# Twelve of twenty position units fetched by broadcast DMA instead of spread by TensorE

## The diff under test

The positions ix of a batch element (80 x 256, f32) are stored to a DRAM buffer. Twelve of the 20 units are then fetched from it by DMA: 4 KB of positions are copied to each of the 128 partitions of one of six SBUF buffers, and ScalarE makes its two Relu passes there, in place, the first with the row number as its bias. The other eight units go on as before, through TensorE's spread and VectorE's clip, with one PSUM spread tile and two SBUF buffers of their own; their three-part positions are loaded to SBUF by eight small DMAs per batch element in place of three. The banks that come free give a second gather bank and a second expert bank. The split is 12 and 8 in every batch element (before: 10 and 10 in the first two, 13 and 7 after).

```diff
-EARLY_DIRECT = (1, 3, 5, 7, 9, 11, 13, 15, 17, 19)
-DIRECT = (1, 4, 7, 10, 13, 16, 19)
-CB = 4
+DIRECT = (1, 4, 6, 9, 11, 14, 16, 19)
+RAMPED = tuple(u for u in range(UNITS) if u not in DIRECT)
+CD = 2
+CR = 6
...
-    "spread": tuple(range(0, 20)), "relu": tuple(range(0, 20)), "ramp": tuple(range(0, 20)),
-    "cap": tuple(u + 0.75 for u in range(0, 20)),
+    "spread": tuple(u - 0.75 for u in DIRECT), "bound": DIRECT,
+    "fetch": tuple(u - 5 for u in RAMPED), "relu": RAMPED, "cap": tuple(u + 0.75 for u in RAMPED),
...
-    "load": -40, "positions": -13.5, "head_weights": 32.5, "load_stream": 33, "store": 91.25,
+    "load": -40, "store_ix": -6, "positions": -4, "head_weights": 33.25, "load_stream": 33.5, "store": 91.25,
...
-        spread_ps = [ps(f"spread_ps{i}", GH * Q) for i in range(2)]
-        gather_ps = ps("gather_ps", 2 * Q)
-        expert_ps = ps("expert_ps", EJ * OUT_D)
+        spread_ps = ps("spread_ps", GH * Q)
+        gather_ps = [ps(f"gather_ps{i}", 2 * Q) for i in range(2)]
+        expert_ps = [ps(f"expert_ps{i}", EJ * OUT_D) for i in range(2)]
...
+        def clip_free(eng, b, u):
+
+            kind, buffers = (DIRECT, CD) if u in DIRECT else (RAMPED, CR)
+            if place(b, u) >= buffers:
+                before, which = divmod(place(b, u) - buffers, len(kind))
+                eng.wait_ge(gather_full, UNITS * before + kind[which] + 1)
...
+            def store_ix(b):
+
+                sp.wait_ge(ix_done, b.n + 1)
+                if b.has(2):
+                    sp.wait_ge(gather_full, UNITS * (b.n - 1))
+                sp.dma_start(bass.AP(units_ix.tensor, b.par * UNITS * GH * Q, [[Q, HALF], [HALF * Q, UNITS // 2], [1, Q]]),
+                             ix[:, :]).then_inc(ix_stored[b.par], 16)
+
+            def fetch(b, u):
+
+                if u == RAMPED[0]:
+                    sp.wait_ge(ix_stored[b.par], 16 * (b.pair + 1))
+                clip_free(sp, b, u)
+                sp.dma_start(clip_of(b, u), bass.AP(units_ix.tensor, (b.par * UNITS + u) * GH * Q, [[0, P], [1, GH * Q]])
+                             ).then_inc(fetched[place(b, u) % CR], 16)
...
             def relu(b, u):
 
-                act.wait_ge(spread_full, UNITS * b.n + u + 1)
-                if b.has(1) or u >= CB:
-                    act.wait_ge(gather_full, UNITS * b.n + u + 1 - CB)
-                nc.scalar.activation(clip[:, u % CB, :], spread_ps[u % 2][:, :], ACT.Relu, bias=1.0, scale=-1.0
+                act.wait_ge(fetched[place(b, u) % CR], 16 * (place(b, u) // CR + 1))
+                nc.scalar.activation(clip_of(b, u), clip_of(b, u), ACT.Relu, bias=rowc(R_RAMP), scale=-1.0
                                      ).then_inc(relu_done, 1)
...
-            def unit(b, u):
-
-                dve.wait_ge(spread_full, UNITS * b.n + u + 1)
-                if b.has(1) or u >= CB:
-                    dve.wait_ge(gather_full, UNITS * b.n + u + 1 - CB)
-                nc.vector.tensor_scalar(clip[:, u % CB, :], spread_ps[u % 2][:, :], 0.0, 1.0, ALU.max, ALU.min
-                                        ).then_inc(direct_done, 1)
+            def bound(b, u):
+
+                dve.wait_ge(spread_full, place(b, u) + 1)
+                clip_free(dve, b, u)
+                nc.vector.tensor_scalar(clip_of(b, u), spread_ps[:, :], 0.0, 1.0, ALU.max, ALU.min).then_inc(bound_done, 1)
...
-                if u % 2 == 0 and (b.has(1) or u >= 2):
-                    pe.wait_ge(gathered_done, UNITS // 2 * b.n + u // 2)
+                pair = UNITS // 2 * b.n + u // 2
+                if u % 2 == 0 and pair >= 2:
+                    pe.wait_ge(gathered_done, pair - 1)
```

More of the change, by code:

```diff
@@ L47 @@
 ROWS = HALF * NK
-ONE = 3 * ROWS
+DIRECT = (1, 4, 6, 9, 11, 14, 16, 19)
+RAMPED = tuple(u for u in range(UNITS) if u not in DIRECT)
+ND, NR = len(DIRECT), len(RAMPED)
+SPREAD = GH * ND
+ONE = 3 * SPREAD
 REP = P // H
 QR = Q // REP
-STARTING = (0, 1)
-EARLY_DIRECT = (1, 3, 5, 7, 9, 11, 13, 15, 17, 19)
-DIRECT = (1, 4, 7, 10, 13, 16, 19)
-CB = 4
+CD = 2
+CR = 6
 VB = 4
@@ L66 @@
 C_ROW = C_SCORE + 2 * REP * 32
-C_IOTA = C_ROW + 8
-C_ALL = C_IOTA + NE
-R_SCALE, R_SHIFT, R_ONE, R_LESS, R_POW, R_EPS = range(6)
+C_ALL = C_ROW + 8
+R_SCALE, R_SHIFT, R_ONE, R_LESS, R_POW, R_EPS, R_RAMP = range(7)
 S_LOC, S_ONES = 0, Q
 S_ALL = S_ONES + P
[L76 to L82, removed]
 def constants():
@@ L106, in constants @@
     s[:, R_EPS] = EPS
-    c[:, C_IOTA:C_IOTA + NE] = np.arange(NE)
+    s[:, R_RAMP] = row
     setup = np.ones((P, S_ALL), np.float32)
@@ L110, in constants @@
     setup[:, S_LOC:S_LOC + Q] = live[:, None] * ((row // 2 % NK + LEFT)[:, None] + np.arange(Q)[None, :])
-    spread = np.zeros((P, ROWS, P), np.float32)
-    for s in range(ROWS):
-        spread[[s, ROWS + s, 2 * ROWS + s], s, :S2 + 1] = 1
+    spread = np.zeros((P, SPREAD, P), np.float32)
+    for s in range(SPREAD):
+        spread[3 * s:3 * s + 3, s, :S2 + 1] = 1
         spread[ONE, s, :S2 + 1] = 1 - np.arange(S2 + 1)
@@ L283, in flat @@
             return a.rearrange("p a b -> p (a b)")
-        spread_ps = [ps(f"spread_ps{i}", GH * Q) for i in range(2)]
-        gather_ps = ps("gather_ps", 2 * Q)
-        expert_ps = ps("expert_ps", EJ * OUT_D)
+        spread_ps = ps("spread_ps", GH * Q)
+        gather_ps = [ps(f"gather_ps{i}", 2 * Q) for i in range(2)]
+        expert_ps = [ps(f"expert_ps{i}", EJ * OUT_D) for i in range(2)]
         misc = [ps(f"misc{i}", 512) for i in range(2)]
-        free_ps = [spread_ps[0][:, 0:512], spread_ps[0][:, 512:1024], spread_ps[1][:, 0:512]]
+        job_banks = [expert_ps[0][:, :], expert_ps[1][:, :], spread_ps[:, 0:512], spread_ps[:, 512:1024]]
         cons = sb("cons", [P, C_ALL])
-        spread = sb("spread", [P, ROWS, P], BF16)
+        spread = sb("spread", [P, SPREAD, P], BF16)
         weigh = sb("weigh", [P, HG, P], BF16)
@@ L340, in program @@
         ix = below
[L341 to L347, removed]
+        ix_parts = sb("ix_parts", [POS, 3, Q], BF16)
+        ix_hi, ix_mid, ix_lo = (ix_parts[:, n, :] for n in range(3))
+        pos = [sb(f"pos{i}", [P, Q], BF16) for i in range(2)]
+        units_ix = nc.dram_tensor("units_ix", (2, UNITS * GH * Q), F32, kind="Internal").ap()
+        clip_d = sb("clip_d", [P, CD, GH * Q])
+        clip_r = sb("clip_r", [P, CR, GH * Q])
         gathered = [sb(f"gathered{i}", [P, UNITS, Q]) for i in range(2)]
@@ L420, in program @@
         pr_loaded = sem("pr_loaded")
+        ix_stored = [sem(f"ix_stored{i}") for i in range(2)]
+        fetched = [sem(f"fetched{i}") for i in range(CR)]
         (pr_begun, table_done, keep_done, setup_mm, setup_v, setup_done, pos_begun, wq_upper_done, wq_split, we_upper_done,
@@ L458, in program, with place, clip_of, job_bank @@
         nS, nV = len(S_JOBS), len(V_JOBS)
[L460 to L466, removed]
+        def place(b, u):
+            return ND * b.n + DIRECT.index(u) if u in DIRECT else NR * b.n + RAMPED.index(u)
+        def clip_of(b, u):
+            return clip_d[:, place(b, u) % CD, :] if u in DIRECT else clip_r[:, place(b, u) % CR, :]
+        def clip_free(eng, b, u):
[3 more added lines that the diff above has]
+                eng.wait_ge(gather_full, UNITS * before + kind[which] + 1)
+        def job_bank(b, j):
+            return j % (len(expert_ps) if gathers(b) else len(job_banks))
         def job_ps(b, j):
-            at = 0 if gathers(b) else j % (1 + len(free_ps))
-            return expert_ps[:, :] if at == 0 else free_ps[at - 1]
+            return job_banks[job_bank(b, j)]
+        def last_job(b, bank):
+            return max(j for j in range(JOBS) if job_bank(b, j) == bank)
         def job_out(eng, b, j):
@@ L524, in positions @@
                 if b.has(2):
[L525 to L528, removed]
-                                 ).then_inc(pos_loaded[b.par], 16)
+                    sp.wait_ge(spread_full, ND * (b.n - 1))
+                sp.wait_ge(ix_hi_done, b.n + 1)
+                sp.wait_ge(ix_mid_done, b.n + 1)
+                sp.wait_ge(ix_lo_done, b.n + 1)
+                for n, u in enumerate(DIRECT):
+                    k, g = u // HG, u % HG
+                    first = UNITS // 2 * GH * (g % 2) + 2 * k + g // 2
+                    sp.dma_start(pos[b.par][3 * GH * n:3 * GH * (n + 1), :],
+                                 ix_parts[first:first + UNITS // 2 * (GH - 1) + 1:UNITS // 2, :, :]
+                                 ).then_inc(pos_loaded[b.par], 16)
+            def store_ix(b):
[10 more added lines that the diff above has]
+                             ).then_inc(fetched[place(b, u) % CR], 16)
             def head_weights(b):
@@ L563, in _ @@
                     head_weights(b)
+                for b, _ in due("store_ix", s):
+                    store_ix(b)
+                for b, n in due("fetch", s):
+                    fetch(b, RAMPED[n])
                 for b, _ in due("positions", s):
@@ L620, in times_q @@
                     pool.wait_ge(q_done, HP * (b.n + 1))
```

(101 more changed lines are left out.)

47 lines of the change are left out of this document (22 added, 25 removed).

## The computation

```python
Qp = q @ Wq.T + bq                     # q: layernorm of x, 256 rows per batch element
off = Qp @ Woff.T + boff               # 16 heads x 5 positions per row
loc_x = mod(ref + off + loc, lens)     # where to look among the 120 context rows
ix = ((loc_x / 119 * 2) * 120 - 1) / 2
x0 = floor(ix); dx = ix - x0           # linear interpolation between two rows
sk = 0.5 * ((1 - dx) * Kh[x0] + dx * Kh[x0 + 1])   # 0 outside the range
sv = 0.5 * ((1 - dx) * Vh[x0] + dx * Vh[x0 + 1])
attn = softmax(Qh * sk / sqrt(16))     # over the 5 positions
x = x + (attn * sv) @ Wo.T + bo
x = x + top2_experts(layernorm(x))
```

## Baseline

| profiled execution | before |
|---|---|
| its own time, and span of the slowest core | 477.05 us, 475.2 us |
| TensorE matmul busy | 398.7 us (84%) |
| VectorE busy | 334.3 us (70%) |
| ScalarE busy | 294.8 us (62%) |
| GpSimd busy | 265.4 us (56%) |
| hardware DMA queue | 15.47 MB, 11.0% of 16 engines' span |
| chain that ended last, by engine | TensorE 50%, issue 17%, VectorE 16%, ScalarE 10% |
| loads of 256 KB of x, issue to landing (median) | 3.1 us |

### Profiler output for the unedited kernel

The page is one execution under the profiler, slowest core; times in us unless marked ns, Lnnn a source line. Parts: engine busy times, 40 slices in busy tenths (PEclk is TensorE's granted clock), DMA queues, the critical chain, the costliest instruction groups (busy, mean ns, idle before and its releaser), DMA issues.

```text
span 475.2 us, 11035 instructions; the slowest of 8 cores (467.9 to 475.2 us)
## 1 busy us (share of the span) xinstructions
PE 398.7 (84%) x3440; PEld 253.5 (53%) x3440; DVE 334.3 (70%) x663; ACT 294.8 (62%) x427; POOL 265.4 (56%) x229
## 2 busy tenths in 40 slices
PE   1567879889778969989998899989988998789785
PEld 1344446445345536556566567545655564556553
DVE  1576865975976856778875968687566758879743
ACT  0349799988699548767859596958684782201110
POOL 2116664556846654559736946687368638327223
PEclk9989899999899989999999999999999999997988
DMA  7940010010020000200120002000200000010000
GB/s 179 329 126 1 5 41 2 19 59 1 8 72 0 2 2 16 61 3 1 34 67 1 3 6 63 2 2 3 63 3 24 8 26 3 7 48 23 2 22 22
DMA packets 16029, 16.16 MB, mean 34 GB/s; under 512 B 5230, under 2 KB 14862, under 8 KB 15718
## 3 DMA queue, kind: packets, MB, share of 16 engines
q1 hardware_dynamic: 15974, 15.47, 11.0%
HBM read 11.40 MB, written 2.10 MB: 28 GB/s over the span
## 4 chain that ended last, share of the span: by engine, by line
PE 50%; issue 17%; DVE 16%; ACT 10%; POOL 2%; DMA 2%; SPq 1%; DVEq 1%; ACTq 0%; POOLq 0%
PE expert_ps L1459 10%; PE gather_ps L1302 10%; PE spread_ps L1286 10%; ACT clip L685 4%; PE spread_ps L1459 4%; PE misc L1353 3%; DVE clip L856 3%; PE misc L1396 3%; ACT clip L692 3%; DVE prod_v L985 2%; PE misc L1412 2%; PE expert_ps L1454 2%; PE misc L1323 2%; PE misc L1339 2%; DMA bq_il_sb<-in_bq_il 2%
## 5 line engine op out<-in xcount | busy, mean ns | idle before, releaser
L624 POOL TENSOR_TENSOR prod_k<-gathered,q_il 128x512 f32<-128x512 f32 x80 | 105.8, 1329 | 77.6 <-ACT gathered L699 53.5
L685 ACT ACTIVATE clip<-spread_ps 128x1024 f32<-128x1024 f32 x98 | 100.7, 1027 | 32.8 <-PE spread_ps L1286 32.2
L1286 PE MATMUL spread_ps<-pos,spread 128*128 128x256 bf16 x640 | 96.1, 276 | 17.4 <-DVE clip L856 12.6
L692 ACT ACTIVATE clip<-clip 128x1024 f32<-128x1024 f32 x98 | 104.4, 1065 | 3.2
L1302 PE MATMUL gather_ps<-clip,dkv 128*32 128x256 f32 x1280 | 89.1, 393 | 8.4 <-ACT clip L692 5.6
L633 POOL TENSOR_TENSOR sum_v<-sum_v,prod_v 128x512 f32<-128x512 f32 x56 | 73.3, 1318 | 40.8 <-DVE prod_v L985 40.5
L856 DVE TENSOR_SCALAR clip<-spread_ps 128x1024 f32<-128x1024 f32 x62 | 75.2, 1212 | 19.8 <-PE spread_ps L1286 19.8
L1286 PEld LDWEIGHTS spread_ps<-pos,spread 128*128 128x128 bf16 x640 | 54.8, 99 | 61.7 <-issue 55.0
L699 ACT COPY gathered<-gather_ps 128x512 f32<-128x512 f32 x80 | 46.9, 586 | 28.5 <-PE gather_ps L1302 28.2
L1302 PEld LDWEIGHTS gather_ps<-clip,dkv 128*32 128x32 f32 x1280 | 34.5, 110 | 41.7 <-issue 29.5
L1459 PE MATMUL expert_ps<-we_hi,mx_lo 128*128 128x512 f32 x92 | 46.8, 509 | 0.0
(11 more groups left out here) (141 smaller groups left out, 662.0 us busy)
## 6 DMA issues: line engine op xcount, KB each, us to landing
x_sb<-in_x SPq DMA_DIRECT2D x8, 256.0 KB, 3.1
gathered<-in_we SPq DMA_DIRECT2D x1, 2048.0 KB, 16.0
stream<-in_x SPq DMA_DIRECT2D x8, 256.0 KB, 2.8
out<-stream SPq DMA_DIRECT2D x8, 256.0 KB, 2.2
spread<-in_spread SPq DMA_DIRECT2D x1, 1280.0 KB, 9.3
ctx_sb<-in_ctx SPq DMA_DIRECT2D x8, 120.0 KB, 3.0
pr_part<-pr_parts SPq DMA_DIRECT2D x24, 40.0 KB, 1.9
wkv_sb<-in_wkv SPq DMA_DIRECT2D x1, 512.0 KB, 6.8
```

The lines of the kernel that those rows point to most:

```text
L624: nc.gpsimd.tensor_tensor(prod_k[:, u:u + 2, :], gathered[b.par][:, u:u + 2, :], q, ALU.mult).then_inc(prod_k_done, 1)
L685: nc.scalar.activation(clip[:, u % CB, :], spread_ps[u % 2][:, :], ACT.Relu, bias=1.0, scale=-1.0).then_inc(relu_done, 1)
L692: nc.scalar.activation(c, c, ACT.Relu, bias=1.0, scale=-1.0).then_inc(cap_done, 1)
L1286: mm = nc.tensor.matmul(spread_ps[u % 2][:, j * Q:(j + 1) * Q], spread[:, h % HALF * NK + k, :], pos[b.par][:, h // HALF, :], start=True, ...
```

## Measured

Change in run time: +8.1%.

The changed kernel takes 514.5 us, the median of 4 runs (512.59 to 533.66), against 475.22 us before. The ratio is 1.0811, with a 95% interval of 1.0754 to 1.0868: it is 8% slower. A ratio is taken from undisturbed executions of both kernels on one chip, so it leaves out the run of 533.66 us, in which the cores of one die ran at a lower clock, and need not be the quotient of the medians.

What follows compares the result with a forecast made beforehand. The prediction took TensorE as the tightest engine from 80 to 360 us (251.9 of 280 us busy), ScalarE after the change; of a 42 us gain there it counted 28, nothing from 360 us on, and forecast 446 us, between 428 and 466.

Steps and rivals of the forecast that it cites:

- TensorE's work leaves the path: From 80 to 360 us, 96 units leave TensorE at 0.45 us each on the chain of waits: about 43 us.
- The fetches hide: Fetches of 512 KB, about 1.8 us each and 170 us in all, issued about five units ahead, should hide.
- The slow side: Rereading one 4 KB row at a third of the rate: 5.3 us fetches feed ScalarE late, about 530 us; slower had 0.11.
- Two gather banks and two expert banks also loosen waits: In PSUM, a second gather bank and a second expert bank were to loosen waits; no size of its own given.
- ScalarE's work stays: From 80 to 360 us, ScalarE does 96 units of two passes in place of 98, at 1028 and 1064 ns.
- I count two thirds of it: Of a 42 us gain from 80 to 360 us, 28 us counted, for kept orders and waits between ScalarE, VectorE and GpSimd.
- the fullest engine: From 80 to 360 us TensorE drops to about 209 us busy, leaving ScalarE fullest with 214; at 90% about 238 us.

## Looking back

### Why the prediction was wrong

The forecast was 446 us, 29 us faster; the kernel became 39 us slower, by the medians. Ratios to the kernel before are turned into time here by its 475.2 us.

**Main cause.** The change brought two new waits that stand in the fixed order of the engines: the way of the positions over SyncE's queue, and the one PSUM tile for the spread. The prediction's sum had no term for either, and counted the exchange of PSUM banks as a relief. Taken away one after the other, they account for nearly all of it: with the store, the eight position loads and every wait for them gone the ratio fell from 1.0811 to 1.0299 (24 us), and with two spread tiles as well to 1.0021 (13 us). With ScalarE given two units less in each of the first two batch elements it came to 0.9949 (3.4 us). These shares depend on the order of the steps, because one wait hides behind another: two spread tiles alone gave 12 us, three position loads instead of eight gave 12 us.

**TensorE's work leaves the path: right in kind, too large in size.** The prediction counted 43 us for 96 units of spread products, 0.45 us each, as if every unit stood on the chain of waits. Before, all 160 units together held 9.6% of that chain, 46 us; after, the 64 that are left hold 3.7%, 19 us. So 27 us left the chain. The sum also took the 43 us of the whole run out of the stretch from 80 to 360 us, which held 118 of the 160 units.

**The fetches hide: right.** They were put at 1.8 us each from the rate of the hardware queue, 0.30 MB/us when active. After the change it moved 65.61 MB in 41.4% of 510.9 us, 0.31 MB/us, so the rate held. From issue to landing a fetch took 5.1 us (median), but ScalarE waited 11.0 us for fetches in the whole run, and cutting each to a sixteenth of its bytes changed the ratio only from 1.0811 to 1.0728, with overlapping intervals. The slow side that the prediction named, fetches that reread one row at a third of the rate and bring about 530 us, did not come about; that it lay near the measured 514.5 us is luck.

**What was left out: the eight small loads.** The sum had no term for the loads that still bring positions for VectorE's units. There are 64 of them, each 0.63 us (median) on SyncE, one after the other, and they can start only when the last position part is done, with the store ahead of them in the same queue. At the boundary before the fifth batch element the chain goes from VectorE's last part at 224.47 us through the loads to the spread at 232.6 us. Before, three loads had gone out as each part was ready, 0.76 to 0.83 us each (medians), and the chain held none of them there. TensorE waited 21.7 us for positions on the slowest core, and not at all before; with three loads in place of eight it waited 6.7 us and the kernel gained 12. The Trainium skill says ("DMA: Bandwidth & Descriptors", Anatomy of one DMA) that a wait on a semaphore is held on the issuing sequencer before the transfer is dispatched. The trace agrees: SyncE stood 18.6 us waiting for the eight stores to land before it issued the first fetch and the position loads behind it. Little of that reached the path: at six of the eight boundaries the loads began within 0.7 us of the last position part, and with fetches that wait for no store the ratio was 1.0734 (1.0691 to 1.0777), which overlaps the changed kernel's 1.0754 to 1.0868.

**"Two gather banks and two expert banks also loosen waits": the trade had the wrong sign.** Those banks were paid for with the second spread tile. TensorE's waits at the spread for VectorE's clip rose from 12.6 to 40.6 us, though there were only 64 spreads in place of 160; giving the tile back at the price of both banks made the kernel 12 us faster. ScalarE, freed of 32.2 us of waiting for spreads, waited 67.3 us for gathers instead of 28.2.

**"ScalarE's work stays": true of the sum, not of the places.** Its busy time went from 294.8 to 301.1 us. But the first two batch elements had ten units on ScalarE and now have twelve, there ScalarE was already 90% busy, and its first pass takes 1150 ns in place of 1028. The two passes now run over the same buffer and differ by 91 ns; the first has its bias in a column, the second a constant. The Trainium skill puts a bias given as a [128,1] operand at about 93 ns more ("ScalarE: Activation LUTs", What ACT_TABLE_LOAD costs). The 91 ns agree; no run here exchanged the bias alone.

**"I count two thirds of it": none came.** With both new waits taken out the time is that of the kernel before (1.0021, interval 0.9984 to 1.0057), although 96 units of spread products are gone there too. The prediction saw TensorE busy for 209 us from 80 to 360 us, and ScalarE, with 214, as the fullest engine; with both waits out TensorE was still busy 233.6 us there, and ScalarE 217.0. Over the whole run TensorE is then 378.4 of 477.0 us busy, where it had been 398.7 of 475.2: it idles 99 instead of 77 us. At its gathers it waits 32 us for ScalarE and VectorE, where it had waited 8. Part of TensorE's saved work was also given back by the clock: the cores show 0.90 to 0.95 there in place of 0.96 to 0.98, and the 1280 gather products kept TensorE busy for 109.9 us (64.5 + 45.4) in place of 89.1; a single one takes 0.38 us (median) in both kernels and 0.64 at most. How much of the time that is stays open: the only run that put work back on TensorE, 400 filler products, raised the clock to between 0.91 and 0.94 and was 15 us slower than the changed kernel. Nor did any run set the engines' order anew for the lighter TensorE.

### What to carry to other kernels

When work moves to DMA, cost the queue that issues it as an engine with its own order: count the issues, their length and every wait ahead of them, and follow the way of the data from its last producer to its first reader. When banks are moved from one buffer to another, the buffer that loses one needs a term of its own in the sum. And where several engines in fixed order are each 74 to 90% busy, as TensorE, ScalarE and VectorE were here from 80 to 360 us, do not count a saving on the fullest one before a run shows that the others can follow.

### What was not expected of the hardware

- Issuing a load of 6 KB held SyncE's queue for 0.63 us and one of 40 KB for 0.77 us (medians, the second with three loads per batch element in place of eight): here the number of loads counts far more than their bytes.
- Ninety-six fetches that copy 4 KB to each of 128 partitions, 50 MB per core, with up to 278 GB/s in a slice behind the start, left the engines' passes as long as before: ScalarE's second pass took 1059 ns with them and 1065 without.
- TensorE's clock fell where it idled, though not in proportion. From 40 to 80 us, where TensorE was busy 24.2 of 40 us, the granted clock was 0.76, so near half of that stretch was at 1.2 GHz and not 2.4. From 160 to 200 us it was busy 32.3 us and the clock was 0.78; from 280 to 320 us, busy 36.3 us, it was 1.00. A run of 16 gather products took 1.91 us at 80 us and 1.00 us at 220 us, in the same kernel:

```profile
80.18 1.91 PE gather_ps L1331 x16
```

```profile
220.58 1.00 PE gather_ps L1331 x16
```
